# Fused four-layer attention chain: the last layer's PSUM banks are dealt out anew and its second pair is normalised on GpSimd

## The chip, the cores and the metric

The kernel runs on one core of a Trainium2 chip. The metric is the device time of one execution in microseconds (us); lower is better. A program on one core is measured alone; two runs of the kernel before are given, and one execution was taken by the hardware profiler.

## The reference

The input is `x`, 4 images of 64 channels and 16 x 16 positions, so N = 256 tokens each. Four attention layers follow one another. In short:

```python
x = x + attention0(x)                       # 32 query/key channels, biases
x = gamma1 * attention1(x) + x              # 8 query/key channels
x = gamma2 * attention2(x) + x              # 64 query/key channels
# last layer, 8 heads of 8 channels
xn = group_norm(x, 32 groups) * gn_w + gn_b
gfeat = mean(xn over positions) @ gproj_w.T + gproj_b
q, k, v = split(qkv_w @ xn + qkv_b)
k = k + 0.1 * gfeat
attn = softmax(q.T @ k * 8 ** -0.5)          # per image and head, 256 x 256
out = proj_w @ (v @ attn.T) + proj_b + 0.1 * gfeat
x = out + x
```

Everything is in float32.

## The kernel before

Two images stand one above the other on the 128 partitions (a pair), and the two pairs, 0 and 1, are worked on in turn through the first three layers. The program is written by hand for each engine: TensorE (PE) has its list of calls from line 561 on, ScalarE (ACT) from 788, VectorE (DVE) from 1039, GpSimd (POOL) in lines 241 to 284, and semaphores (`wait_ge`, `then_inc`) tie them. Each engine works its list strictly in the order written.

**The last layer** works in 8 units, `u` = 0 to 7: unit u is pair u // 4, image u // 2 % 2 of it, and a group of 4 heads. For each unit these steps run, and their names return in all parts below:

- `stack(u)` (PE, L445, 4 matmuls): puts keys and queries of the group, split into a high and a low part, into `stack_bank`. `stack_copy(u)` (ACT, L762) copies them to SBUF as `QKS`.
- `score3(u, two)` (PE, L465, 4 matmuls for two heads; `two` is 0 or 1): scores with the query on the partitions. `maxima_of(u, two)` (DVE, L990, a reduce over 128 x 1024) takes their maxima.
- `parts_of_maxima(u)` (POOL, L274 and L276) splits the maxima into a high and a low part, `max_rows(u)` (PE, L479, 2 matmuls) turns them into rows, and `add_max_rows(u)` (DVE, L997) adds the rows to the queries, as `QSA`.
- `score_t(u, two)` (PE, L499, 4 matmuls): scores with the key on the partitions, less the maxima. `exps_t(u, two)` (ACT, L769, 128 x 1024) takes the exponents into `E3`.
- `mix3(u)` (PE, L517, 16 matmuls): values times exponents. `o_copy` (ACT or DVE) copies the result, `turn3` (PE, L540) transposes it, `divide3` (DVE, L1021 and L1026) divides by the sums, and at the end, once per pair, `back3` (L551), `ot_copy`, `out3` (L558), `result` and the store.

**PSUM** has 8 banks of 512 float32 a partition. The rows of maxima and the stacks share `stack_bank`, so `stack(u + 2)` waits for `add_max_rows(u)`, and `max_rows(u)` waits for `stack_copy(u + 2)`. `mix_bank` takes `mix3(u)`, even units left and odd units right, and is copied once for two units. `score_t` has two banks for all units up to 5, so each of its calls waits for the exponents of the call ahead of it. `E3` has 2 buffers.

**The second pair's way in:** `statistics(1)`, `group_means(1)` (PE, L410), `group_variance(1)` (DVE, L937 to L940), the root on POOL (L265), `normalise(1)` (DVE, L947 to L953), `project3(1)` (PE, L417 feature, L420 keys, L424 queries), `high_parts(1)` (ACT, L743 and L746), `low_keys(1)` and `low_queries(1)` (DVE, L981 and L975). Its projections lie in banks of which the upper scores need one, so `score3` of units 0 and 1 uses other banks (`score_banks`), and `score3(1, 1)` waits for the bank of `score3(1, 0)`.

`keep_clock(n, bank)` (L293) is n matmuls on zeros, whose result nobody reads.

## Time and profile before

| | us |
|---|---|
| two runs shown | 85.0 and 90.62, median 87.81 |
| the profiled execution's own time | 83.33 |
| its span, first to last instruction | 81.4 |
| span up to the first `stack(0)` | 37.77 |
| PE busy, share of the span | 72.6, 89% |
| DVE busy, share of the span | 52.1, 64% |
| ACT busy, share of the span | 45.6, 56% |
| POOL busy, share of the span | 10.9, 13% |

The span leaves out 1.9 us of the profiled execution's time that lie around it. Busy time of PE is modelled to the end of each matmul, and neighbours overlap, so start times tell more than busy shares. In a timeline row the first number is the start, the second the time until the last instruction of the row has ended; what stands in brackets is the idle time of the engine ahead of it, with what ended it.

### The profile page before, as it was taken

The numbers are of one execution on the slowest core, as the hardware profiler recorded it, in microseconds if no ns is written. First come the engines' busy times: TensorE is split into PE (matmuls) and PEld (weight loads), VectorE is DVE, ScalarE is ACT, GpSimd is POOL, SyncE is SP. The second block draws the span as 40 slices with busy tenths as digits, with TensorE's granted clock in tenths as the row PEclk, the third lists the DMA queues.
The fourth block names the chain that finished last, engine by engine and source line by source line (L and its number), as shares of the span: only waits on it lengthen the run. The fifth ranks groups of instructions, "written<-read, shape, count | busy, mean of one in ns | idle before, by whom it ended". The sixth has DMA issues, their size and how long they took to land.

```text
span 81.4 us, 1647 instructions
## 1 busy us (share of the span) xinstructions
PE 72.6 (89%) x613; PEld 50.3 (62%) x613; DVE 52.1 (64%) x109; ACT 45.6 (56%) x103; POOL 10.9 (13%) x41
## 2 busy tenths in 40 slices
PE   4999988997988999999898988999989989999960
PEld 4777856663467667676676777657656556555730
DVE  1137636595556368758798496997876889656330
ACT  1433986574095639424532883929795875674310
POOL 7976000000000000200022010202012020200000
PEclk9999999999999999999999999999999999999999
DMA  0891000000000000000000000000000000000011
GB/s 12 241 321 42 0 0 0 0 8 0 0 4 0 0 0 0 8 4 0 0 0 0 0 0 0 8 0 0 0 0 0 8 0 0 0 8 0 0 64 64
DMA packets 1304, 1.61 MB, mean 20 GB/s; under 512 B 145, under 2 KB 913, under 8 KB 1297
## 3 DMA queue, kind: packets, MB, share of 16 engines
q1 hardware_dynamic: 1008, 1.38, 5.3%
q10 hardware_dynamic: 288, 0.14, 0.6%
q8 instruction: 5, 0.08, 0.4%
q14 instruction: 3, 0.02, 0.1%
HBM read 1.25 MB, written 0.26 MB: 19 GB/s over the span
## 4 chain that ended last, share of the span: by engine, by line
PE 65%; DVE 14%; ACT 9%; issue 4%; DMA 3%; POOL 1%; DVEq 0%; ACTq 0%
PE PS L517 10%; PE PS L499 8%; PE PS L376 8%; PE PS L402 6%; PE PS L349 4%; PE PS L479 4%; ACT E L769 4%; PE PS L389 4%; DMA W<-pack 3%; PE PS L445 3%; DVE NM L990 3%; PE PS L465 3%; PE PS L293 3%; DVE QSA L997 2%; DVE NM L886 2%
## 5 line engine op out<-in xcount | busy, mean ns | idle before, releaser
L990 DVE TENSOR_REDUCE NM<-PS 128x4 f32<-128x1024 f32 x16 | 19.5, 1222 | 4.0 <-PE PS L465 3.9
L769 ACT ACTIVATE E<-PS 128x1024 f32<-128x1024 f32 x16 | 16.3, 1024 | 8.5 <-PE PS L499 8.1
L725 ACT ACTIVATE E<-PS,NM 128x256 f32<-128x256 f32 x24 | 11.0, 476 | 2.7 <-DVE NM L886 2.7
L293 PE MATMUL PS<-idle 128*128 128x256 f32 x53 | 11.0, 335 | 1.2 <-DVE idle L871 1.2
L886 DVE TENSOR_REDUCE NM<-PS 128x2 f32<-128x512 f32 x12 | 7.6, 686 | 3.4 <-PE PS L376 3.4
L293 PEld LDWEIGHTS PS<-idle 128*128 128x128 f32 x53 | 8.6, 220 | 2.0 <-DVE idle L871 1.2
L499 PE MATMUL PS<-QSA,QKS 32*128 32x256 f32 x64 | 7.7, 322 | 1.1 <-ACT E L769 0.6
L517 PE MATMUL PS<-E,VA 128*32 128x256 f32 x128 | 8.6, 385 | 0.0
L499 PEld LDWEIGHTS PS<-QSA,QKS 32*128 32x128 f32 x64 | 4.9, 183 | 4.8 <-DVE QSA L997 2.9
L762 ACT ACTIVATE QKS<-PS,W 128x512 fp32r<-128x512 f32 x8 | 5.5, 686 | 3.8 <-PE PS L445 3.8
L465 PE MATMUL PS<-QKS 24*128 24x256 f32 x64 | 5.7, 326 | 0.4 <-ACT QKS L762 0.3
L265 POOL TENSOR_TENSOR GM<-GM,half_pow 128x1 f32<-128x1 f32 x2 | 1.1, 552 | 33.5 <-DVE GM L940 33.5
L725 ACT ACTIVATION_READ_ACCUMULATOR E<-PS,NM 128x1 f32 x24 | 5.0, 209 | 0.0
L389 PE MATMUL PS<-W,E 128*128 128x128 f32 x32 | 5.0, 279 | 0.0
L274 POOL CAST AUGW<-NM 128x8 fp32r<-128x8 f32 x8 | 1.6, 197 | 24.2 <-DVE NM L990 24.2
L465 PEld LDWEIGHTS PS<-QKS 24*128 24x128 f32 x64 | 3.6, 183 | 1.9 <-ACT QKS L762 0.8
L517 PEld LDWEIGHTS PS<-E,VA 128*32 128x32 f32 x128 | 3.3, 109 | 2.2 <-ACT E L769 0.2
L997 DVE SCALAR_TENSOR_TENSOR QSA<-PS,W,QKS 128x256 fp32r<-128x256 f32 x8 | 3.8, 480 | 1.3 <-PE PS L479 1.0
L402 PE MATMUL PS<-ET,V 128*64 128x256 f32 x32 | 4.3, 388 | 0.3 <-DVE ET L905 0.3
L376 PE MATMUL PS<-K,Q 32*128 32x256 f32 x32 | 4.3, 394 | 0.0
L389 PEld LDWEIGHTS PS<-W,E 128*128 128x128 f32 x32 | 3.7, 144 | 0.9 <-ACT E L725 0.6
L479 PE MATMUL PS<-ident_r,AUGW 128*128 128x128 f32 x16 | 3.4, 294 | 0.9 <-ACT QKS L762 0.4
(106 smaller groups left out, 116.0 us busy)
## 6 DMA issues: line engine op xcount, KB each, us to landing
W<-pack SPq DMA_DIRECT2D x2, 256.0 KB, 4.3
W<-pack SPq DMA_DIRECT2D x1, 320.0 KB, 4.9
X<-x SPq DMA_DIRECT2D x2, 128.0 KB, 2.6
out<-Y SPq DMA_DIRECT2D x2, 128.0 KB, 1.7
W<-pack ACTq DMA_DIRECT2D x1, 72.0 KB, 2.8
W<-pack ACTq DMA_DIRECT2D x1, 64.0 KB, 2.8
```

The costliest lines, as they stand in the source:

```text
L293: pe.matmul(bank[:, 0:N], idle[:, 0:P], idle[:, :], start=True, stop=True)
L376: mm = pe.matmul(bank[:, half * N:(half + 1) * N], halves(lhs, rows, half), rhs[rows, :], start=True, stop=True)
L389: tp = pe.transpose(bank[:, m * N + n * HALF:m * N + (n + 1) * HALF], E[p][b][:, n, m * HALF:(m + 1) * HALF], ident)
L402: mm = pe.matmul(bank_c[p][b * C:(b + 1) * C, 0:N], lhs[:, m, b * C:(b + 1) * C], rhs[b][:, m, :], start=(m == 0), stop=(m == 1))
L465: mm = pe.matmul(bank[:, at:at + N], QKS[u % 4][rows, 0, half * HALF:(half + 1) * HALF], QKS[u % 4][rows, 1, :], start=True, stop=True)
L479: mm = pe.matmul(stack_bank[:, half * HALF:(half + 1) * HALF], AUGW[u % 2][:, half, :], ident_r[:, :], start=True, stop=True)
L499: mm = pe.matmul(t_of(u, two)[:, at:at + N], QKS[u % 4][rows, 1, m * HALF:(m + 1) * HALF], QSA[u % 2][rows, :], start=True, stop=True)
L517: mm = pe.matmul(mix_of(u)[j * QUAD:(j + 1) * QUAD, :], VA[p][:, m, b, g * HPG + j, :], E3[u % 2][:, j, m, :], start=(m == 0), stop=(m == 1))
L725: e = act.activation(E[p][b][:, half, :], bank[:, half * N:(half + 1) * N], ACT.Exp, bias=NM[p][b][:, half:half + 1], accum_out=SUM[p][:, ...
L769: act.activation(E3[u % 2][:, 2 * two:2 * two + 2, :, :].rearrange("k j m q -> k (j m q)"), t_of(u, two)[:, :], ACT.Exp, scale=float(HD) * ...
L886: dve.tensor_reduce(NM[p][b][:, :], bank.rearrange("r (h c) -> r h c", h=2), AX.X, ALU.max, negate=True).then_inc(maxima[p], 1)
L990: dve.tensor_reduce(to, score_banks(u, two).rearrange("q (j h k) -> q j h k", j=2, h=2), AX.X, ALU.max, negate=True).then_inc(maxima3, 1)
```

## The change

The last layer is rearranged; the computation stays the same.

1. The rows of maxima go to the right half of `mix_bank` (`row_bank`); `mix3(0)` to `mix3(5)` all use its left half, and each is copied by itself (`o_copy(u)`, ACT; units 5 and 6 on DVE). `stack(u)` now waits for `stack_copy(u - 1)` alone. The new ties are `max_rows(u)` after `o_copy(u - 3)`, and `mix3(u)` after `add_max_rows(u + 2)` and `o_copy(u - 1)`.
2. The second pair's projections use `stack_bank`, its means `mix_bank`, its values the left half of `mix_bank`. `score3(u, 0)` always has the lower banks and `score3(u, 1)` the upper.
3. The second pair's normalisation runs on POOL: two small operations (`second_factors`) ahead of `parts_of_maxima(0)`, one small one and the 128 x 256 one behind it. DVE gets a copy of one column in exchange.
4. `E3` has 3 buffers.
5. The orders of PE, ACT and DVE change; `keep_clock` calls fall from 22 to 12 matmuls between `stack(1)` and `score_t(1, 1)`, by one in the tail, and two of them move in the first layer.

```diff
-        E3 = [sb(f"E3{i}", [P, HPG, 2, N]) for i in range(2)]
+        E3 = [sb(f"E3{i}", [P, HPG, 2, N]) for i in range(3)]
...
-        k3_banks = [bank_b[0][:, 0:N], bank_c[1][:, 0:N]]
-        q3_banks = [bank_a[0][:, 0:N], mix_bank[:, 0:N]]
-        v3_banks = [bank_c[0][:, 0:N], bank_d[1][:, N:2 * N]]
+        row_bank = mix_bank[:, N:2 * N]
+        k3_banks = [bank_b[0][:, 0:N], stack_bank[:, 0:N]]
+        q3_banks = [bank_a[0][:, 0:N], stack_bank[:, N:2 * N]]
+        v3_bank = mix_bank[:, 0:N]
+        mean_banks = [stack_bank, mix_bank]
...
+            def second_factors():
+
+                m = GM[1]
+                pool.wait_ge(rstd[1], 1)
+                pool.tensor_tensor(m[:, 4:5], m[:, 3:4], col("gn_w"), ALU.mult)\
+                    .then_inc(second_norm, 1)
+                pool.wait_ge(second_norm, 1)
+                pool.tensor_scalar(m[:, 5:6], m[:, 8:9], m[:, 4:5], col("gn_b"), ALU.mult,
+                                   ALU.subtract).then_inc(second_norm, 1)
...
+                pool.tensor_scalar(m[:, 6:7], MV[1][:, 0:1], m[:, 4:5], m[:, 5:6], ALU.mult,
+                                   ALU.subtract).then_inc(second_norm, 1)
+                pool.tensor_scalar(XN[1][:, :], X[1][:, :], m[:, 4:5], m[:, 5:6], ALU.mult,
+                                   ALU.subtract).then_inc(xn_out[1], 1)
+
             group_rstd(0)
             group_rstd(1)
+            second_factors()
             parts_of_maxima(0)
+            second_normalised()
...
+                    pe.wait_ge(stat[0], 8)
+                else:
+                    pe.wait_ge(second_norm, 3)
+                    pe.wait_ge(stack_out, 4)
+                pe.matmul(mean_banks[p][:, 0:1], w("wg3"), GM[p][:, 6:7], start=True, stop=True)\
                     .then_inc(gfeat_made[p], 1)
                 pe.wait_ge(xn_out[p], 1)
...
-                elif u < 3:
+                else:
                     pe.wait_ge(stack_out, u)
-                else:
-                    pe.wait_ge(aug_out, u - 2)
-                    if u == 3:
-                        keep_clock(2, stack_bank)
+                if u == 4:
+                    pe.wait_ge(q_low[1], 1)
...
                 pe.wait_ge(stack_out, u + 1)
-                if u == 2 and two == 1:
-                    pe.wait_ge(k_low[1], 1)
-                    pe.wait_ge(v_out[1], 4)
-                elif u in (1, 2):
-                    pe.wait_ge(maxima3, 2 * u - 1 + 2 * two if u == 1 else 4)
-                elif u > 2:
+                if u > 0:
                     pe.wait_ge(maxima3, 2 * u - 1 + two)
-                bank = score_banks(u, two)
+                elif two == 1:
+                    pe.wait_ge(x_new[1], 3)
+                bank = score_bank(two)
...
-                if u + 2 < UNITS:
-                    pe.wait_ge(stack_out, u + 3)
-                else:
-                    pe.wait_ge(aug_out, u)
-                    pe.wait_ge(on_out, 1)
+                if u == 1:
+                    pe.wait_ge(stat[1], 8)
+                elif u == 2:
+                    pe.wait_ge(v_out[1], 4)
+                elif u > 2:
+                    pe.wait_ge(o_out, u - 2)
...
-                if u in (2, 4):
-                    pe.wait_ge(o_out, u // 2)
+                if u < 6:
+                    pe.wait_ge(aug_out, u + 3)
+                if 0 < u < 6:
+                    pe.wait_ge(o_out, u)
...
             project(0, 0)
-            keep_clock(3, bank_d[0])
             project(0, 1)
             score(0, 0)
+            keep_clock(2, bank_d[0])
             score(0, 1)
             values(0, X[0], 0)
             values(0, X[1], 1)
 
-            keep_clock(3, bank_d[0])
+            keep_clock(4, bank_d[0])
             turn(0, 0, 0)
...
-            keep_clock(4, bank_c[1])
+            keep_clock(4, bank_b[1])
             score3(1, 0)
             stack(2)
-            keep_clock(6, bank_c[1])
+            keep_clock(6, bank_b[1])
+            score3(1, 1)
             max_rows(0)
-            keep_clock(4, bank_c[1])
+            stack(3)
+            keep_clock(2, bank_b[1])
 
             score_t(0, 0)
+            score3(2, 0)
             project3(1)
-            score3(1, 1)
+            score3(2, 1)
             score_t(0, 1)
+            max_rows(1)
             values(3, XN[1], 1)
-            stack(3)
-            score3(2, 0)
-            max_rows(1)
-            pe.wait_ge(q_low[1], 1)
-            keep_clock(4, mix_bank)
 
             score_t(1, 0)
-            score3(2, 1)
+            score3(3, 0)
+            score3(3, 1)
+            max_rows(2)
             stack(4)
-            keep_clock(2, mix_bank)
...
                 act.wait_ge(k_made[p], 1)
-                act.wait_ge(stat[p], 9)
+                act.wait_ge(stat[p], (9, 7)[p])
+                if p == 1:
+                    act.wait_ge(q_made[1], 4)
...
-                if u >= 2:
-                    act.wait_ge(mixed3, u - 1)
+                if u >= 3:
+                    act.wait_ge(mixed3, u - 2)
...
+            def o_copy(u):
+
+                act.wait_ge(mixed3, u + 1)
+                if u >= 4:
+                    act.wait_ge(turned3, u // 2 - 1)
+                act.activation(OS[u // 2 % 2][:, u % 2, :], mix_of(u), ACT.Copy).then_inc(o_out, 1)
...
+                if p == 1:
+                    dve.tensor_copy(m[:, 8:9], mean_banks[1][:, 0:1]).then_inc(stat[1], 1)
...
             def add_max_rows(u):
                 dve.wait_ge(aug_made, u + 1)
+                if u == 1:
+                    dve.wait_ge(v_made[1], 4)
                 if u >= 2:
                     dve.wait_ge(scores_t, 2 * u - 2)
-                dve.scalar_tensor_tensor(QSA[u % 2][:, :], stack_bank[:, 0:N], col("minus_ones_rows"),
+                dve.scalar_tensor_tensor(QSA[u % 2][:, :], row_bank, col("minus_ones_rows"),
                                          QKS[u % 4][:, 0, :].bitcast(f32), ALU.add, ALU.add)\
...
+            def o_copy_v(u):
+
+                dve.wait_ge(mixed3, u + 1)
+                dve.wait_ge(turned3, u // 2 - 1)
+                dve.tensor_copy(OS[u // 2 % 2][:, u % 2, :], mix_of(u)).then_inc(o_out_v, 1)
...
             maxima_of(0, 1)
-            normalise(1)
+            maxima_of(1, 0)
             add_max_rows(0)
 
-            maxima_of(1, 0)
+            maxima_of(1, 1)
             global_feature(1)
-            maxima_of(1, 1)
+            maxima_of(2, 0)
+            maxima_of(2, 1)
+            add_max_rows(1)
+
             low_keys(1)
             low_queries(1)
-            add_max_rows(1)
-
-            maxima_of(2, 0)
...
-            divide3(0, (0, 1), 1)
             maxima_of(7, 0)
             add_max_rows(6)
 
             maxima_of(7, 1)
-            o_copy2()
+            divide3(0, (0, 1), 1)
             add_max_rows(7)
 
             divide3(1, (0, 1), 2)
-            o_copy3()
+            o_copy_v(5)
+            o_copy_v(6)
             divide3(2, (0, 1), 3)
             divide3(3, (0,), 4)
```

**PE, the second pair's way in.** Names: `KH`, `KL`, `QH`, `QL` with `sel` are `stack`, `QKS` alone `score3`, `QSA,QKS` `score_t`, `ident_r,AUGW` `max_rows`, `GM,W` and `XN,W` `project3` (last of its rows: values), `E,VA` `mix3`, `idle` `keep_clock`. Before, from `stack(3)` to `score_t(1, 0)`:

```order
L445 MATMUL PS<-KH,sel_kh 128x256
L445 MATMUL PS<-KL,sel_kl 128x256
L445 MATMUL PS<-QH,sel_qh 128x256
L445 MATMUL PS<-QL,sel_ql 128x256
L465 MATMUL PS<-QKS 128x256 [waits maxima3,stack_out]
L465 MATMUL PS<-QKS 128x256 x3
L479 MATMUL PS<-ident_r,AUGW 128x128 [waits stack_out,max_parts]
L479 MATMUL PS<-ident_r,AUGW 128x128
L293 MATMUL PS<-idle 128x256 [waits q_low1]
L293 MATMUL PS<-idle 128x256 x3
L499 MATMUL PS<-QSA,QKS 128x256 [waits exps3,aug_out]
L499 MATMUL PS<-QSA,QKS 128x256 x3
```

And now, `stack(3)`, `keep_clock(2)` and `score_t(0, 0)` first:

```order
L468 MATMUL PS<-KH,sel_kh 128x256 [waits stack_out]
L468 MATMUL PS<-KL,sel_kl 128x256
L468 MATMUL PS<-QH,sel_qh 128x256
L468 MATMUL PS<-QL,sel_ql 128x256
L315 MATMUL PS<-idle 128x256 x2
L520 MATMUL PS<-QSA,QKS 128x256 [waits turned_out11,turned_out1,aug_out]
L520 MATMUL PS<-QSA,QKS 128x256 x3
L485 MATMUL PS<-QKS 128x256 [waits maxima3,stack_out]
```

and from `score_t(0, 1)` to `score_t(1, 0)`:

```order
L520 MATMUL PS<-QSA,QKS 128x256 [waits exps3,aug_out]
L520 MATMUL PS<-QSA,QKS 128x256 x3
L500 MATMUL PS<-ident_r,AUGW 128x128 [waits stat1,max_parts]
L500 MATMUL PS<-ident_r,AUGW 128x128
L328 MATMUL PS<-W,XN 128x128 [waits stat1]
L328 MATMUL PS<-W,XN 128x128
L520 MATMUL PS<-QSA,QKS 128x256 [waits exps3,aug_out]
L520 MATMUL PS<-QSA,QKS 128x256 x3
```

`stack(3)` has moved ahead of `score_t(0, 0)`, `score3(2, 0)` ahead of the projections, and between `max_rows(1)` and `score_t(1, 0)` there are no zero matmuls.

**PE, one steady unit.** Before, from `score3(4, 1)` to the first two rows of `stack(6)`:

```order
L465 MATMUL PS<-QKS 128x256 [waits maxima3,stack_out]
L465 MATMUL PS<-QKS 128x256 x3
L499 MATMUL PS<-QSA,QKS 128x256 [waits exps3,aug_out]
L499 MATMUL PS<-QSA,QKS 128x256 x3
L479 MATMUL PS<-ident_r,AUGW 128x128 [waits stack_out,max_parts]
L479 MATMUL PS<-ident_r,AUGW 128x128
L517 MATMUL PS<-E,VA 32x256 [waits v_out0,exps3]
L517 MATMUL PS<-E,VA 32x256 x7
L499 MATMUL PS<-QSA,QKS 128x256 [waits exps3,aug_out]
L499 MATMUL PS<-QSA,QKS 128x256 x3
L445 MATMUL PS<-KH,sel_kh 128x256 [waits aug_out]
L445 MATMUL PS<-KL,sel_kl 128x256
```

Now, from `max_rows(3)` to `score_t(3, 0)`:

```order
L500 MATMUL PS<-ident_r,AUGW 128x128 [waits o_out,max_parts]
L500 MATMUL PS<-ident_r,AUGW 128x128
L468 MATMUL PS<-KH,sel_kh 128x256 [waits stack_out]
L468 MATMUL PS<-KL,sel_kl 128x256
L468 MATMUL PS<-QH,sel_qh 128x256
L468 MATMUL PS<-QL,sel_ql 128x256
L520 MATMUL PS<-QSA,QKS 128x256 [waits exps3,aug_out]
L520 MATMUL PS<-QSA,QKS 128x256 x3
L538 MATMUL PS<-E,VA 32x256 [waits aug_out,o_out,v_out0,exps3]
L538 MATMUL PS<-E,VA 32x256 x7
L520 MATMUL PS<-QSA,QKS 128x256 [waits exps3,aug_out]
L520 MATMUL PS<-QSA,QKS 128x256 x3
```

`stack(5)` and `max_rows(3)` have changed places around the scores, `max_rows` stands ahead of the second `score_t`, and `mix3` waits for `aug_out` and `o_out`.

**DVE, the second pair's way in**, from `maxima_of(0, 1)` to the first two maxima of unit 2 (TENSOR_REDUCE is `maxima_of`, QSA is `add_max_rows`). Before:

```order
L990 TENSOR_REDUCE NM<-PS 128x2x2 [waits scores3,stat1]
L947 TENSOR_TENSOR GM<-GM,W 128x1 [waits rstd1]
L948 SCALAR_TENSOR_TENSOR GM<-PS,GM,W 128x1 [waits stat1]
L951 SCALAR_TENSOR_TENSOR GM<-MV,GM 128x1 [waits stat1]
L953 TENSOR_SCALAR XN<-X,GM 128x256
L997 SCALAR_TENSOR_TENSOR QSA<-PS,W,QKS 128x256 [waits aug_made]
L990 TENSOR_REDUCE NM<-PS 128x2x2 [waits scores3]
L969 SCALAR_TENSOR_TENSOR GM<-PS,feature_bias 128x1 [waits gfeat_made1]
L969 SCALAR_TENSOR_TENSOR GM<-PS,feature_bias 128x1
L990 TENSOR_REDUCE NM<-PS 128x2x2 [waits scores3]
L981 SCALAR_TENSOR_TENSOR KL<-PS,GM,KH 128x256 [waits k_high1]
L975 SCALAR_TENSOR_TENSOR QL<-PS,W,QH 128x256 [waits q_high1]
```

Now:

```order
L1016 TENSOR_REDUCE NM<-PS 128x2x2 [waits scores3,stat1]
L1016 TENSOR_REDUCE NM<-PS 128x2x2 [waits scores3]
L1025 SCALAR_TENSOR_TENSOR QSA<-PS,W,QKS 128x256 [waits aug_made]
L1016 TENSOR_REDUCE NM<-PS 128x2x2 [waits scores3]
L993 SCALAR_TENSOR_TENSOR GM<-PS,feature_bias 128x1 [waits gfeat_made1]
L993 SCALAR_TENSOR_TENSOR GM<-PS,feature_bias 128x1
L1016 TENSOR_REDUCE NM<-PS 128x2x2 [waits max_parts,scores3] x2
L1025 SCALAR_TENSOR_TENSOR QSA<-PS,W,QKS 128x256 [waits v_made1,aug_made]
L1007 SCALAR_TENSOR_TENSOR KL<-PS,GM,KH 128x256 [waits q_high1,k_high1]
L999 SCALAR_TENSOR_TENSOR QL<-PS,W,QH 128x256 [waits q_high1]
L1016 TENSOR_REDUCE NM<-PS 128x2x2 [waits max_parts,scores3]
L1025 SCALAR_TENSOR_TENSOR QSA<-PS,W,QKS 128x256 [waits scores_t,aug_made]
```

The four operations of `normalise(1)` are gone, `maxima_of(1, 0)` stands ahead of `add_max_rows(0)`, and `KL` and `QL` stand behind `add_max_rows(1)`.

## Rows read from the trace of the kernel before

**Rows 1.** Busy time by engine in the steady stretch: busy us (instructions) in order

```profile
core 0: us, PE busy (x) PEld busy (x) DVE busy (x) ACT busy (x) POOL busy (x), PEclk, DMA share, GB/s
...
54.35:68.91 14.56, 13.79 (x152) 8.75 (x152) 11.84 (x16) 10.90 (x13) 1.64 (x8) 1.00 0.01 1
```

**Rows 2.** Waits in the same stretch: us in total, times, longest

```profile
DVE NM L990 <- PE PS L465: 2.3, 3, 0.9
```

**Rows 3.** Timeline, one steady unit, from `score_t(4, 0)` to `score_t(5, 0)`

```profile
61.69 0.50 PE L499 MATMUL PS<-QSA,QKS 32*128 32x256 f32 x4
...
62.23 1.03 ACT L769 ACTIVATE E<-PS 128x1024 f32<-128x1024 f32 x1 [0.90 <-PE PS L499]
...
62.78 0.51 PE L465 MATMUL PS<-QKS 24*128 24x256 f32 x8
63.15 0.68 ACT L762 ACTIVATE QKS<-PS,W 128x512 fp32r<-128x512 f32 x1
63.33 1.23 DVE L990 TENSOR_REDUCE NM<-PS 128x4 f32<-128x1024 f32 x1 [0.92 <-PE PS L465]
...
63.98 0.41 PE L479 MATMUL PS<-ident_r,AUGW 128*128 128x128 f32 x2
...
64.32 1.07 PE L517 MATMUL PS<-E,VA 128*32 128x256 f32 x16
64.47 0.47 DVE L997 SCALAR_TENSOR_TENSOR QSA<-PS,W,QKS 128x256 fp32r<-128x256 f32 x1
64.86 1.22 DVE L990 TENSOR_REDUCE NM<-PS 128x4 f32<-128x1024 f32 x1
...
65.32 0.50 PE L499 MATMUL PS<-QSA,QKS 32*128 32x256 f32 x4
```

**Rows 4.** Timeline, the second pair's way in, up to `score_t(2, 0)`

```profile
39.73 0.39 PE L445 MATMUL PS<-KH,sel_kh 128*128 128x256 f32 x1
...
40.51 0.69 ACT L762 ACTIVATE QKS<-PS,W 128x512 fp32r<-128x512 f32 x1 [1.00 <-PE PS L445]
...
41.55 1.23 DVE L990 TENSOR_REDUCE NM<-PS 128x4 f32<-128x1024 f32 x1
...
43.26 0.41 DVE L953 TENSOR_SCALAR XN<-X,GM 128x256 f32<-128x256 f32 x1
...
43.86 0.48 DVE L997 SCALAR_TENSOR_TENSOR QSA<-PS,W,QKS 128x256 fp32r<-128x256 f32 x1 [0.19 <-PE PS L479]
...
44.40 0.50 PE L499 MATMUL PS<-QSA,QKS 32*128 32x256 f32 x4
...
45.39 0.22 DVE L969 SCALAR_TENSOR_TENSOR GM<-PS,feature_bias 128x1 f32<-128x1 f32 x2
...
46.12 0.50 PE L465 MATMUL PS<-QKS 24*128 24x256 f32 x4
...
50.06 0.39 PE L499 MATMUL PS<-QSA,QKS 32*128 32x256 f32 x2
...
50.17 0.39 PE L465 MATMUL PS<-QKS 24*128 24x256 f32 x2
...
53.81 0.48 DVE L997 SCALAR_TENSOR_TENSOR QSA<-PS,W,QKS 128x256 fp32r<-128x256 f32 x1
...
54.35 0.50 PE L499 MATMUL PS<-QSA,QKS 32*128 32x256 f32 x4
```

**Rows 5.** Timeline, operations of GpSimd

```profile
3.16 0.53 POOL L248 MEMSET sel_qh<- 128x512 f32 x1
...
34.05 0.55 POOL L265 TENSOR_TENSOR GM<-GM,half_pow 128x1 f32<-128x1 f32 x1 [26.54 <-DVE GM L940]
...
43.12 0.21 POOL L276 TENSOR_TENSOR AUGW<-NM,AUGW 128x8 fp32r<-128x8 f32 x1
```

**Rows 6.** Timeline, `score_t(7, 0)` with `score_t(7, 1)`, and `mix3(7)`

```profile
71.78 0.77 PE L499 MATMUL PS<-QSA,QKS 32*128 32x256 f32 x8
...
74.47 1.07 PE L517 MATMUL PS<-E,VA 128*32 128x256 f32 x16
```

**Rows 7.** Timeline, the opening on PE

```profile
4.25 1.07 PE L293 MATMUL PS<-idle 128*128 128x256 f32 x3
...
5.68 2.00 PE L376 MATMUL PS<-K,Q 32*128 32x256 f32 x16
```

121 lines of the change are left out of this document (52 added, 69 removed).

## Prediction

> **What bounds the kernel now.** I read the busy shares of the steady stretch first, then its waits, then the timeline of one unit, and only then the second pair's way in, where the change cuts deepest. The stretch from `score_t(2, 0)` to `score_t(6, 0)`, 54.35 to 68.91, holds four equal units, so a unit takes 14.56 / 4 = 3.64 us. PE is busy for 13.79 of it [rows 1]; DVE waits for PE's scores, 2.3 us in 3 times, and not the other way round [rows 2]. One unit shows why [rows 3]: `score_t(4, 0)` starts at 61.69, its exponents at 62.23, the stack copy at 63.15 and ends at 63.83, `max_rows(5)` starts 0.15 later, `mix3(3)` at 64.32, and behind it, in PE's order, the next unit's `score_t` at 65.32. That is 0.54 + 0.92 + 0.68 + 0.15 + 0.34 + 1.00 = 3.63: a ring over PE and ACT, held together by `stack_bank`, in which `max_rows` waits for the copy. Anything shorter must break it at that place.
>
> The way in is looser [rows 4]. From `score_t(0, 0)` at 44.40 to `score_t(2, 0)` at 54.35 pass 9.95 us for two units, 2.67 more than two steady ones. DVE spends its time up to 43.67 on the second pair's normalisation, `score3(1, 1)` starts only at 46.12, since it needs the bank of `score3(1, 0)` and stands behind the projections, and `score_t(1, 0)` comes at 50.06.
>
> **The way in after the change.** I place the instructions one behind the other, with the spacings of the rows. DVE's added copy of one column I take at 0.1; the nearest rows are the two one-column operations at 45.39, 0.22 together [rows 4], so its bounds are 0 and 0.2.
> - `maxima_of(0, 1)` moves from 41.55 to 41.65. One maxima follows another at 1.14 (63.33 to 64.47, [rows 3]), so `maxima_of(1, 0)` runs from 42.79 to 44.0, in the time that the normalisation had. `add_max_rows(0)` starts at 43.96 instead of 43.86, and `score_t(0, 0)` at 44.50 instead of 44.40.
> - `maxima_of(1, 1)` follows 0.39 behind that QSA (64.47 to 64.86, [rows 3]): 44.35 to 45.58. Its scores have their own bank and are long made.
> - `stack(3)` stands ahead of `score_t(0, 0)` now, at about 43.73; its copy starts 0.78 later (39.73 to 40.51, [rows 4]), ends at 45.2, and the projections, which need the bank, start at 45.35. PE reaches them at 44.50 + 0.43 + 0.43 = 45.36, so this new wait costs nothing.
> - The feature's two small DVE operations come 0.56 behind that matmul (0.99 from `score_t(0, 0)` to them less its 0.43, [rows 4]): 45.92 to 46.25. Then `maxima_of(2, 0)` and `(2, 1)`, to 48.6, QSA(1) at 48.53, and `score_t(1, 0)` 0.54 later (53.81 to 54.35, [rows 4]), at 49.07. That is 0.99 earlier than now.
> - KL and QL take DVE to 49.8, `maxima_of(3, 0)` can start 0.55 behind its scores (62.78 to 63.33, [rows 3]), at 50.05, and QSA(2) at 51.19. `mix3(0)` has the new wait for QSA(2): 51.73. With 1.0 for the mix (64.32 to 65.32, [rows 3]) `score_t(2, 0)` starts at 52.74, **1.61 earlier** than 54.35.
>
> **GpSimd's part.** The root ends at about 42.25; two one-column operations at 0.21 each, the price of a 128 x 8 one at 43.12 [rows 5], with 0.07 ahead of each, end at 42.8, and `parts_of_maxima(0)` cannot start before 42.95. The cover is 0.15. Behind it, from 43.5, come one small operation and the 128 x 256 one. No row shows such an operation on this engine. A fill of 512 columns takes 0.53 [rows 5], which would make 0.27 for 256; the 128 x 8 subtraction at 0.21, if all of it went by the column, would make 6.7. Those are the ends. I take 0.6, near the fill, since eight columns cannot be what makes 0.21 when 512 cost 0.53. XN is then ready at 44.3, 1.3 before the keys' matmul at 45.6. This part costs nothing as long as that cover of 1.3 holds.
>
> **The steady units.** Two rings can bind. The first is the old one with `max_rows` and `stack` in the other order: `score_t` 0.43 and `score3` 0.44 on PE, `max_rows` 0.25, `stack` to its copy 0.78, the copy at most 0.68, exponents 1.02, and 0.14 to the next `score_t`, 3.74 by these upper prices; a stack behind a full-height matmul and a copy that the exponents overlap take 0.08 and 0.09 off, which gives 3.57. The second is new: `score_t` 0.43, `score3` to its maxima 0.55, 1.14 to QSA, 0.54 to `mix3`, mix 1.0: 3.66 [rows 3, 4]. So a unit takes 3.66, against 3.64 now: the wait of `max_rows` for the stack copy goes, and the wait of `mix3` for QSA, which stands behind a whole maxima on DVE, takes its place. The separate copies lie under this: a copy starts about 0.13 behind the next `score_t` and must be out of ACT's way when that one's exponents are due, 0.54 behind its start. Four units give back 0.1, so `score_t(6, 0)` starts 1.5 earlier, at 67.4.
>
> **The tail.** With `score_t(5, 0)` at 63.72 the last maxima end at 67.45, QSA(7) ends 1.6 later at 69.0, and `score_t(7, 0)` starts at 69.1, where it now starts at 71.78 [rows 6]. Most of that is lent: `mix3(5)` has moved behind it, so `score_t(7, 1)` starts at 70.5 and `mix3(6)` at 70.95. From `mix3(6)` to `mix3(7)` the work is as before, 1.99, so `mix3(7)` starts at 72.94 instead of 74.47 [rows 6], 1.53 earlier. What follows is unchanged.
>
> **The opening.** Three zero matmuls at 4.25 go, so the first scores no longer start at 5.68 behind them but when ACT's query copy is done, 0.24 earlier [rows 7]. Two come in behind these scores and one more ahead of the transposes, and the transposes of the first image wait for PE. I take 0.1 of gain, with 0 and 0.24 as ends.
>
> **Sum:** 1.53 + 0.1 = 1.6 us off the profiled execution's 83.33: **81.7**, 2.0% less. The two runs shown are 85.0 and 90.62, so executions of one kernel lie 1.7 to 7.3 above the profiled one, which nothing in the profile explains. The mean of the three is 86.3; the same 1.6 off it gives **84.7**, my number for the runs.
>
> **Rivals.**
>
> *A, the unit gets shorter.* If `mix3` finds QSA made, since maxima start sooner than I place them, the ring of `score_t` and exponents alone is left: 2 x (0.54 + 1.02 + 0.14) = 3.40. Four units at 0.24 less than now and not 0.02 more bring 1.04 on top: 2.65 off in all, 83.7 for the runs. For it: the spacings on DVE are from a stretch in which DVE waited. Against it: the 1.14 + 0.54 stand in the rows. Chance 0.2.
>
> *B, the unit gets longer and eats the gain.* The copy of one unit's mix now stands between exponents every time. If it holds ACT back 0.2 in each of five units, 1.0 is gone: 0.6 off, 85.7. The same would come from PE's own order. The rows show `score3` of the upper heads starting at 50.17 between the halves of `score_t` at 50.06 [rows 4], so a matmul for other rows of the array doesn't wait for the one ahead, and I let `score3(u, 1)` run inside `score3(u, 0)`. The Trainium skill, "TensorE: Matmul & The Clock Gate", Part 3, says that matmuls start and end in strict program order; by that rule each unit's first ring is 0.22 longer, 3.79 instead of 3.57, and binds. Here the row disagrees with the rule. In sum by that ring: 4 x 0.13 = 0.5 less gain. Chance of B 0.14.
>
> *C, slower: GpSimd holds up the second pair.* The place is XN, which `project3(1)` waits for, with all of PE behind it. Up to 0.6 + 1.3 = 1.9 us for that one operation nothing happens; beyond it every microsecond moves the rest. It breaks even at 3.5, is slower by 2% from 5.2 on, and at the upper end of 6.7 it costs 4.8 - 1.6 = 3.2 us: 89.5 for the runs. The same holds for a stall in the two operations ahead of `parts_of_maxima(0)`, whose cover is only 0.15 and whose break-even is 1.75. Against it: the root of the first pair, the first of its kind, takes 0.55 [rows 5], with no delay ahead of it; only a two-operation scale has never run here. The Trainium skill, "GPSIMD Engine Reference", 2.1, says that the first call of a freshly loaded function pays about 6 us that no instruction shows; by that page this would be 4 us slower than before. No row here shows such a load at a first call. Chance 0.12.
>
> **Chances and range.** The forecast, 1.0 to 2.2 off, has 0.54. A measurement of this kernel can tell about 2%, 1.7 us, from no change, and my sum lies on that line: 0.25 of the forecast falls above it, 0.29 below. With A faster 0.45; with B same 0.43; with C slower 0.12. The range takes in A's lower end on the quiet scale (83.33 - 2.2 = 81.1), and above the forecast on the noisy one up to 88.5, where C begins to matter.
>
> **What would show it.** Right: `score_t(1, 0)` near 49.1 and `score_t(2, 0)` near 52.7; a unit of 3.6 to 3.7 with `mix3` waiting for QSA and `max_rows` for nothing; XN on GpSimd under 1 us; `mix3(7)` near 72.9. Wrong: `mix3` waiting for a copy, or PE's L417 or L420 (their new lines) waiting for GpSimd; a gap on GpSimd behind the root; `score_t(2, 0)` early and the end not, which would mean that the steady ring is longer than 3.66.

## The result and the profile after

| us | before | after |
|---|---|---|
| median of the runs | 85.1 (83.16 to 90.8, 10 runs) | 82.12 (81.79 to 86.19, 11 runs) |
| ratio of undisturbed executions | 1 | 0.9815, 95% interval 0.9752 to 0.9878 |
| time and span of an undisturbed execution | 83.3 and 81.4 | 82.0 and 79.8 |
| units: `score_t(2, 0)` to `score_t(6, 0)`, divided by 4 | 3.64 | 3.66 |

Undisturbed are the executions within 1.5% of the fastest one of their kernel, and the ratio compares these alone.

The change takes 1.85% off. The interval holds 2%, so whether it is more or less than 2% isn't told apart. The profiled execution of after took 85.96 with a span of 83.8, and not 82.0 and 79.8 as undisturbed: TensorE ran its first matmuls at half pace for 8.7 us longer than in the profile of before (until 13.7 and not 5.0), which moves everything behind them by about 4 us. It changes nothing else: in the profile of e3 below, at full pace from 5.5 us, `stack(0)` stands at 38.09 and every later start within 0.01 of those here. So times behind the first `stack(0)` are counted from it here (37.77 in before, 41.95 in after).

Starts from `stack(0)`, read from the timelines of the two profiles:

| us from `stack(0)` | before | predicted | after |
|---|---|---|---|
| `score_t(0, 0)` | 6.63 | 6.73 | 6.94 |
| `score_t(1, 0)` | 12.29 | 11.30 | 11.16 |
| `score_t(2, 0)` | 16.58 | 14.97 | 14.70 |
| `score_t(6, 0)` | 31.14 | 29.6 | 29.34 |
| `mix3(7)` | 36.70 | 35.17 | 34.89 |
| end | 43.64 | 42.1 | 41.84 |

1.88 us are won up to `score_t(2, 0)`, four units give back 0.08, and the tail adds nothing: 1.80. The spans differ by 1.6, so 0.2 of it is lost ahead of `stack(0)`. The times differ by 1.3 alone: outside the span lie 1.9 us before and 2.2 after.

Timeline of after, DVE in the second pair's way in (answers to [rows 4]):

```profile
45.22 0.15 DVE L959 COPY GM<-PS 128x1 f32<-128x1 f32 x1
...
45.79 2.36 DVE L1016 TENSOR_REDUCE NM<-PS 128x4 f32<-128x1024 f32 x2
48.24 0.48 DVE L1025 SCALAR_TENSOR_TENSOR QSA<-PS,W,QKS 128x256 fp32r<-128x256 f32 x1
48.64 1.22 DVE L1016 TENSOR_REDUCE NM<-PS 128x4 f32<-128x1024 f32 x1
49.98 0.22 DVE L993 SCALAR_TENSOR_TENSOR GM<-PS,feature_bias 128x1 f32<-128x1 f32 x2
50.12 2.49 DVE L1016 TENSOR_REDUCE NM<-PS 128x4 f32<-128x1024 f32 x2
52.57 0.48 DVE L1025 SCALAR_TENSOR_TENSOR QSA<-PS,W,QKS 128x256 fp32r<-128x256 f32 x1
52.97 0.48 DVE L1007 SCALAR_TENSOR_TENSOR KL<-PS,GM,KH 128x256 fp32r<-128x256 f32 x1
53.36 0.48 DVE L999 SCALAR_TENSOR_TENSOR QL<-PS,W,QH 128x256 fp32r<-128x256 f32 x1
53.89 1.23 DVE L1016 TENSOR_REDUCE NM<-PS 128x4 f32<-128x1024 f32 x1
```

No row has an idle time in brackets: from 45.22 to 55.1 one operation follows the other, six maxima among them. DVE is what bounds this stretch now.

GpSimd in the same stretch (answers to [rows 5]):

```profile
45.83 0.55 POOL L266 TENSOR_TENSOR GM<-GM,half_pow 128x1 f32<-128x1 f32 x1 [7.04 <-DVE GM L964]
46.46 0.19 POOL L285 TENSOR_TENSOR GM<-GM,W 128x1 f32<-128x1 f32 x1
46.76 0.38 POOL L288 TENSOR_SCALAR GM<-GM,W 128x1 f32<-128x1 f32 x1
47.09 0.20 POOL L275 CAST AUGW<-NM 128x8 fp32r<-128x8 f32 x1
47.37 0.21 POOL L277 TENSOR_TENSOR AUGW<-NM,AUGW 128x8 fp32r<-128x8 f32 x1
47.56 0.37 POOL L295 TENSOR_SCALAR GM<-MV,GM 128x1 f32<-128x1 f32 x1
47.91 1.25 POOL L297 TENSOR_SCALAR XN<-X,GM 128x256 f32<-128x256 f32 x1
```

XN takes 1.25 and ends at 49.16. PE, in the same stretch, reaches its reader at 49.81 and without a wait:

```profile
48.89 0.50 PE L520 MATMUL PS<-QSA,QKS 32*128 32x256 f32 x4
49.23 0.39 PE L485 MATMUL PS<-QKS 24*128 24x256 f32 x4
49.59 0.35 PE L444 MATMUL PS<-GM,W 128*128 128x1 f32 x2
49.81 0.68 PE L447 MATMUL PS<-XN,W 128*128 128x256 f32 x2
...
53.11 0.50 PE L520 MATMUL PS<-QSA,QKS 32*128 32x256 f32 x4 [0.66 <-DVE QSA L1025]
```

Then the steady stretch, `score_t(2, 0)` to `score_t(6, 0)`, by engine (columns of [rows 1]) and by its waits (columns of [rows 2]):

```profile
56.65:71.29 14.64, 12.48 (x157) 8.38 (x154) 11.13 (x13) 11.48 (x15) 1.70 (x9) 1.00 0.00 1
```

```profile
DVE NM L1016 <- PE PS L485: 3.5, 4, 0.9
...
PE PS L538 <- DVE QSA L1025: 1.8, 4, 0.4
ACT E L789 <- PE PS L520: 0.7, 1, 0.7
```

PE is busy for 12.48 of 14.64, where it had 13.79 of 14.56 [rows 1], and still the unit is not shorter: `mix3` (L538) now waits 0.4 in each unit for QSA, and DVE waits for PE's scores up to 0.9 in each. The two hold each other up in a ring. One unit, in the timeline of after, lines of three engines put in order of time:

```profile
56.65 0.39 PE L520 MATMUL PS<-QSA,QKS 32*128 32x256 f32 x2
56.78 0.39 ACT L798 ACTIVATE OS<-PS 128x256 f32<-128x256 f32 x1 [0.40 <-PE PS L538]
56.79 0.38 PE L485 MATMUL PS<-QKS 24*128 24x256 f32 x2
56.88 0.28 PE L520 MATMUL PS<-QSA,QKS 32*128 32x256 f32 x2
...
57.20 1.03 ACT L789 ACTIVATE E<-PS 128x1024 f32<-128x1024 f32 x1
...
57.44 1.23 DVE L1016 TENSOR_REDUCE NM<-PS 128x4 f32<-128x1024 f32 x1 [0.80 <-PE PS L485]
58.58 0.47 DVE L1025 SCALAR_TENSOR_TENSOR QSA<-PS,W,QKS 128x256 fp32r<-128x256 f32 x1
...
59.31 1.07 PE L538 MATMUL PS<-E,VA 128*32 128x256 f32 x16 [0.44 <-DVE QSA L1025]
60.31 0.39 PE L520 MATMUL PS<-QSA,QKS 32*128 32x256 f32 x2
```

0.79 from `score_t` to the maxima, 1.14 to QSA, 0.73 to the mix, 1.00 to the next `score_t`: 3.66.

### The profile page after: what moved, and what is told of

It reads as the page before. It is cut to its first block, busy times and chain, and to the rows that moved or that the text cites. A ratio compares the mean times of both kernels' runs of the same rounds, so it can differ in the third digit from the quotient of the medians.

```text
span 83.8 us, 1638 instructions
## 1 busy us (share of the span) xinstructions
PE 73.3 (88%) x602; PEld 51.1 (61%) x602; DVE 51.0 (61%) x106; ACT 46.7 (56%) x106; POOL 13.0 (15%) x45
## 2 busy tenths in 40 slices
DMA packets 1303, 1.61 MB, mean 19 GB/s; under 512 B 144, under 2 KB 912, under 8 KB 1296
## 3 DMA queue, kind: packets, MB, share of 16 engines
HBM read 1.25 MB, written 0.26 MB: 18 GB/s over the span
## 4 chain that ended last, share of the span: by engine, by line
PE 67%; DVE 14%; issue 10%; ACT 5%; DVEq 0%
PE PS L398 10%; PE PS L538 10%; PE PS L315 7%; PE PS L424 6%; PE PS L371 5%; PE PS L520 5%; PE PS L485 4%; DVE QSA L1025 4%; PE PS L411 4%; PE PS L468 3%; PE PS L328 2%; DVE NM L907 2%; ACT E L741 2%; PE PS L354 2%; PE PS L561 2%
## 5 line engine op out<-in xcount | busy, mean ns | idle before, releaser
L538 PE MATMUL PS<-E,VA 128*32 128x256 f32 x128 | 8.6, 384 | 2.1 <-DVE QSA L1025 2.1
L315 PE MATMUL PS<-idle 128*128 128x256 f32 x42 | 9.2, 354 | 1.2 <-DVE idle L892 1.2
L315 PEld LDWEIGHTS PS<-idle 128*128 128x128 f32 x42 | 7.2, 238 | 2.4 <-issue 1.2
L520 PE MATMUL PS<-QSA,QKS 32*128 32x256 f32 x64 | 7.4, 322 | 1.3 <-DVE QSA L1025 0.8
L520 PEld LDWEIGHTS PS<-QSA,QKS 32*128 32x128 f32 x64 | 4.7, 183 | 5.2 <-issue 3.9
L538 PEld LDWEIGHTS PS<-E,VA 128*32 128x32 f32 x128 | 3.8, 109 | 4.5 <-issue 3.1
L398 PE MATMUL PS<-K,Q 32*128 32x256 f32 x32 | 6.4, 535 | 0.0
L485 PE MATMUL PS<-QKS 24*128 24x256 f32 x64 | 5.8, 307 | 0.4 <-ACT QKS L782 0.3
L926 DVE COPY ET<-PS 128x512 f32<-128x512 f32 x4 | 2.8, 692 | 3.5 <-PE PS L411 3.4
L398 PEld LDWEIGHTS PS<-K,Q 32*128 32x128 f32 x32 | 3.7, 252 | 1.9 <-issue 0.8
L798 ACT ACTIVATE OS<-PS 128x256 f32<-128x256 f32 x6 | 2.3, 384 | 4.4 <-PE PS L538 4.4
L485 PEld LDWEIGHTS PS<-QKS 24*128 24x128 f32 x64 | 3.9, 184 | 1.3 <-ACT QKS L782 0.8
```

Of the source, the lines that this page charges most:

```text
L315: pe.matmul(bank[:, 0:N], idle[:, 0:P], idle[:, :], start=True, stop=True)
L398: mm = pe.matmul(bank[:, half * N:(half + 1) * N], halves(lhs, rows, half), rhs[rows, :], start=True, stop=True)
L485: mm = pe.matmul(bank[:, at:at + N], QKS[u % 4][rows, 0, half * HALF:(half + 1) * HALF], QKS[u % 4][rows, 1, :], start=True, stop=True)
L520: mm = pe.matmul(t_of(u, two)[:, at:at + N], QKS[u % 4][rows, 1, m * HALF:(m + 1) * HALF], QSA[u % 2][rows, :], start=True, stop=True)
L538: mm = pe.matmul(mix_of(u)[j * QUAD:(j + 1) * QUAD, :], VA[p][:, m, b, g * HPG + j, :], E3[u % 3][:, j, m, :], start=(m == 0), stop=(m == 1))
```

## The experiments

Each is the changed kernel with one edit, but for e7, which starts from the kernel before. Starts are from `stack(0)` of each profile, unless said otherwise, and stand against the column "after" above.

**e1: normalisation back on DVE.**

```diff
-            second_factors()
             parts_of_maxima(0)
-            second_normalised()
...
             maxima_of(0, 1)
+            normalise_second()
             maxima_of(1, 0)
```

> The changed kernel with the second pair's normalisation back on DVE, between maxima_of(0, 1) and maxima_of(1, 0); all else as changed. Theory 1 (the gain is made by the early scores of unit 1 and the stacks that no longer wait; GpSimd's part only keeps DVE free): DVE is held 0.98 us more ahead of maxima_of(1, 0), of which 0.4 lies in a time when it would wait for the projections anyway; score_t(1, 0) and all behind it come about 0.55 us later than in the changed kernel, so about 1.1 to 1.3 of the 1.6 us gain stay. Theory 2 (GpSimd's part is the gain): nearly all of the 1.6 us is lost, score_t(1, 0) comes 12.3 us behind stack(0), as in the kernel before.

Undisturbed executions 82.38 and 82.44, spans 80.6 and 80.7 against 79.8; `score_t(0, 0)` at 7.65 and `score_t(1, 0)` at 11.87, 0.71 later each, nearer to the 0.55 of theory 1 than to theory 2. So GpSimd's part is worth 0.7 us by the starts and 0.8 to 0.9 by the spans, but only 0.4 of the time: outside the span lie 1.8 us here and 2.2 in after. In the profiled execution (84.84) the clock fell as well, which the windows of this kernel show in the third column from the end (columns of [rows 1]):

```profile
45.00:52.50 7.50, 5.82 (x52) 4.35 (x51) 7.39 (x13) 5.67 (x9) 0.82 (x4) 1.00 0.00 0
52.50:59.40 6.90, 6.88 (x54) 4.11 (x54) 3.76 (x4) 3.87 (x5) 0.82 (x4) 0.51 0.01 2
```

PE had been busy for 5.82 of 7.50 (up to the fall 5.87 of 7.57; after, at the same distance from `stack(0)`, has 6.50 of 7.57), and then ran for 6.8 us at the lower of its two levels. The unit from `score_t(2, 0)` to `score_t(3, 0)` took 5.20 there, and 3.65 later on.

**e2: XN computed twice on GpSimd,** to measure its cover.

```diff
+                pool.tensor_scalar(XN[1][:, :], X[1][:, :], m[:, 4:5], m[:, 5:6], ALU.mult,
+                                   ALU.subtract).then_inc(second_norm, 1)
+                pool.wait_ge(second_norm, 4)
                 pool.tensor_scalar(XN[1][:, :], X[1][:, :], m[:, 4:5], m[:, 5:6], ALU.mult,
                                    ALU.subtract).then_inc(xn_out[1], 1)
```

> The changed kernel with XN computed twice on GpSimd, one after the other, so that this operation costs 1.25 us more there than the 1.25 us the trace of the changed kernel shows. Theory 1 (XN has a cover of about 0.65 us ahead of the keys' matmul): the projections wait for GpSimd about 0.6 us, and score_t(1, 0) comes 0.3 to 0.6 us later than in the changed kernel. Theory 2 (GpSimd is already what project3(1) waits for): everything from the projections on comes the whole 1.25 us later.

Timeline of this kernel, GpSimd:

```profile
47.65 1.25 POOL L297 TENSOR_SCALAR XN<-X,GM 128x256 f32<-128x256 f32 x1
49.00 1.25 POOL L300 TENSOR_SCALAR XN<-X,GM 128x256 f32<-128x256 f32 x1
```

The second one adds 49.00 - 47.65 = 1.35, and PE now waits for it ahead of the keys' matmuls:

```profile
50.30 0.70 PE L450 MATMUL PS<-XN,W 128*128 128x256 f32 x2 [0.64 <-POOL XN L300]
```

`score_t(1, 0)` came at 11.97, 0.81 later, which is more than the 0.3 to 0.6 of theory 1, and the end 0.81 later too; the undisturbed execution took 82.83, span 80.8 instead of 79.8. So of XN's cover about 0.5 was left (1.35 - 0.81), and what goes beyond it delays the rest. This is the place that rival C named; that every further microsecond would do the same is its claim, and one added length can't show it.

**e8: the scores of the next unit back behind the projections.**

```diff
-            score3(1, 1)
             max_rows(0)
...
             score_t(0, 0)
-            score3(2, 0)
             project3(1)
-            score3(2, 1)
+            score3(1, 1)
+            score3(2, 0)
             score_t(0, 1)
             max_rows(1)
+            score3(2, 1)
```

> The changed kernel with only score3(1, 1), score3(2, 0) and score3(2, 1) moved back in PE's order: (1, 1) and (2, 0) behind the projections and (2, 1) behind max_rows(1), as before the change; banks, GpSimd's part and all other orders as changed. Theory 1: this undoes what makes the gain; maxima_of(1, 1) starts only behind the projections, score_t(1, 0) comes about 13.5 us behind stack(0) instead of 11.2, and the run is about 2.1 us longer than the changed kernel, so no faster than the kernel before. Theory 2 (banks and GpSimd's part make the gain, the order of these scores does not): within 0.5 us of the changed kernel.

All four executions lay between 88.29 and 93.43. In the profiled one, the fastest, the clock fell in the way in:

```profile
37.84:48.70 10.86, 8.67 (x72) 6.90 (x70) 7.59 (x17) 4.18 (x7) 3.27 (x8) 1.00 0.00 0
48.70:62.30 13.60, 12.63 (x85) 8.67 (x86) 8.95 (x11) 7.85 (x11) 1.45 (x7) 0.50 0.01 1
```

`score_t(1, 0)` is 3.24 later (2.3 by theory 1), but 3.5 us of the way to it ran at 0.50. Up to 48.7 the clock was full, and there the order's cost shows by itself, in `maxima_of(1, 1)`:

```profile
47.17 1.23 DVE L1016 TENSOR_REDUCE NM<-PS 128x4 f32<-128x1024 f32 x1 [2.67 <-PE PS L485]
```

It starts 9.33 behind `stack(0)`, where after has it at 6.69 (48.64, in the rows of DVE above): 2.64 later at full clock. DVE had no idle time in after from there to QSA(1), so QSA(1) and `score_t(1, 0)` move with it. That is more than the whole gain of 1.80: without the early scores nothing of it is left. The further cost of the other moved calls, and the 2.1 us of the whole run, can't be told from that of the clock.

**e4: QSA ahead of the maxima on DVE,** so that the mix doesn't wait behind one. Four such pairs changed places:

```diff
-            maxima_of(4, 0)
-            add_max_rows(3)
 
+            add_max_rows(3)
+            maxima_of(4, 0)
             maxima_of(4, 1)
```

> The changed kernel with DVE's order in the steady units changed: add_max_rows(u) ahead of both maxima of unit u + 1 instead of between them. Theory 1 (a unit is now the ring score_t, score3, maxima, QSA, mix3 of 3.66 us, and QSA behind a maxima is why mix3 waits): the wait of mix3 for QSA goes, but DVE now waits for the rows in every unit, and the ring of two maxima, GpSimd's split, max_rows and QSA becomes the longest at 3.83 us; the run is 0.9 to 1.0 us longer than the changed kernel and max_rows waits for GpSimd. Theory 2 (the unit is bound by PE and ACT, and mix3's wait for QSA covers nothing): the unit falls to 3.4 to 3.57 us and the run gets 0.4 to 1.0 us shorter.

The profiled execution: 82.71, span 80.5. Its units are 3.42, 3.82, 3.83 and 3.64, the end is 0.69 later. Its waits from `score_t(2, 0)` to `score_t(6, 0)`:

```profile
DVE QSA L1025 <- PE PS L500: 4.4, 4, 1.2
```

DVE now stands idle in front of QSA, waiting for `max_rows`, for 1.1 in each unit, while the maxima that it could do lie behind QSA in its list. The wait of the mix is gone and a longer one is there, with the unit of 3.83 that theory 1 gave. So the ring through DVE is real, and the changed kernel's order on DVE is the better one.

**e3: two E3 buffers instead of three.**

```diff
-        E3 = [sb(f"E3{i}", [P, HPG, 2, N]) for i in range(3)]
+        E3 = [sb(f"E3{i}", [P, HPG, 2, N]) for i in range(2)]
```

> The changed kernel with two exponent buffers instead of three: exps_t(u) waits for mix3(u - 2) instead of mix3(u - 3). Theory 1: mix3(u - 2) ends on PE just ahead of score_t(u, 0), and the exponents start 0.54 us behind that, so the wait is always over; the same time within 0.2 us, the unit stays at 3.66. Theory 2 (the third buffer is what keeps ACT running while mix3 waits for QSA): the exponents of a unit start 0.1 to 0.4 us later, 0.5 to 2 us in all.

82.05 and 82.11, span 79.9; every start within 0.01 of after's. The third buffer is worth nothing.

**e5: the first half of the next scores ahead of `score_t`** in each unit, so that DVE's maxima start earlier (the same pair of lines for units 3 to 5, and `score3(4, 0)` ahead of `mix3(0)`):

```diff
-            score_t(3, 0)
             score3(5, 0)
+            score_t(3, 0)
             score3(5, 1)
```

> The changed kernel with score3(u + 2, 0) moved ahead in PE's order: score3(4, 0) ahead of mix3(0), and for u = 3 to 5 score3(u + 2, 0) ahead of score_t(u, 0). Theory 1 (the unit is the ring score_t, score3, maxima, QSA, mix3): without the 0.43 of score_t in it the ring is 3.2 and the next longest binds, 3.53 to 3.57 us a unit over ACT and PE; 0.3 is lost once at score3(4, 0), three units win 0.1 each, so the run is 0.0 to 0.3 us shorter than the changed kernel, and mix3's wait for QSA shrinks. Theory 2 (something else holds the unit at 3.66): unit unchanged, run 0.3 us longer.

81.28 and 81.32 at best, spans 79.1 and 79.2, against 81.79 and 79.6 of after. The profiled execution (82.41) ran at a granted clock of 0.97 in the mean, since it fell from 52.0 on for 3.4 us; behind that stretch its units were 3.49, 3.42 and 3.34, shorter than the 3.53 to 3.57 of theory 1.

**e9: more zero matmuls in the opening.**

```diff
-            keep_clock(9, bank_d[0])
+            keep_clock(11, bank_d[0])
...
             project(0, 1)
+            keep_clock(2, bank_d[0])
             score(0, 0)
```

> The changed kernel with 11 instead of 9 zero matmuls ahead of the first projection and 2 more between project(0, 1) and score(0, 0), so that PE is never idle from 1.2 us to the first scores. Theory 1 (in the profile of the changed kernel PE runs at half pace up to 13.7 us of the span because the stretch ahead of 5 us is not full enough; the profile of the kernel before had full pace from 5.0 us): full pace from 5.0 us in all or nearly all executions, median near 82.0. Theory 2 (what the first 5 us hold does not decide it): about half of the executions still 4 us longer, as with the changed kernel, in which 5 of 13 were.

81.98 to 84.19 in four executions, `stack(0)` at 38.47 of the span in the profiled one, with full pace from 5.6 us, not the 5.0 of theory 1. None lay as high as the 86 of after, but after has executions of both kinds, and four are too few. Inconclusive for the half pace; the added matmuls cost 0.2 to 0.4 (81.98 against 81.79, both at best; 38.47 against e3's 38.09).

**e10: the 12 zero matmuls of the way in left out.**

```diff
-            keep_clock(4, bank_b[1])
             score3(1, 0)
             stack(2)
-            keep_clock(6, bank_b[1])
...
-            keep_clock(2, bank_b[1])
```

> The changed kernel without its 12 zero matmuls in the second pair's way in. They lie in times when PE waits, so without a change of the clock nothing gets later, and max_rows(0) or the stacks may start up to 0.1 us earlier. Theory 1 (their worth is that PE stays at the full clock through the way in): the granted clock falls to 0.5 for 7 to 14 us behind stack(0) in some or most executions, as it did in the profiles of e1_norm_dve and e8_late_scores, and those take 1.5 to 4 us longer. Theory 2 (the changed way in is dense enough without them): same time within 0.3 us in all.

90.63 to 97.1. The profiled execution (92.44), by windows:

```profile
38.29:45.00 6.71, 5.25 (x39) 4.30 (x38) 5.65 (x13) 2.34 (x4) 2.55 (x7) 0.88 0.00 0
45.00:75.00 30.00, 29.34 (x198) 19.64 (x197) 16.53 (x22) 16.79 (x23) 2.99 (x13) 0.51 0.00 1
```

The clock falls at 43.4, inside the first window. Up to there PE was busy for 3.76 of 5.14 us, where after has 4.72 of 5.14. It stays at the lower level for 30.7 us, though PE's rows are busy for 29.34 of the 30.00 in the second window; a unit takes 5.31 at this level. Against the profile of e3, whose opening ended at much the same time (5.5 us there, 5.9 here), the span is 10.4 us longer (90.3 to 79.9), 0.34 for each us at the lower level. So twelve matmuls on zeros, 1.99 us of PE's time in after (0.72, 0.87 and 0.40), were worth 10 us in this execution. The two quickest (90.63 and 90.68, 8.6 above after) had a mean clock of 0.923 in a span of 88.5, thus 13.6 us at the lower level. At 0.34 a us, an estimate, that makes 4.6; the other 4 us are what a long half pace in the opening costs, which the missing matmuls needn't have brought. Neither was traced. That the missing matmuls make the clock fall shows in all four executions, at mean clocks of 0.82 to 0.92; of after's thirteen, one is under 0.998.

**e6 and e7: the opening by itself.** e6 puts its zero matmuls where the kernel before had them; e7 is the kernel before with the new places.

```diff
             project(0, 0)
+            keep_clock(3, bank_d[0])
             project(0, 1)
             score(0, 0)
-            keep_clock(2, bank_d[0])
...
-            keep_clock(4, bank_d[0])
+            keep_clock(3, bank_d[0])
```

> The changed kernel with the zero matmuls of the first layer where they were before (three between the two projections, three ahead of turn(0, 0, 0)). Theory 1: their new places lost what is missing between the 1.80 us gained behind stack(0) and the 1.6 us of the spans: an undisturbed span of 79.5 to 79.6 instead of 79.8, time 81.7, the first stack(0) near 37.75. Theory 2 (the prediction's sentence on the opening, 0 to 0.24 gained by the new places): span 79.8 to 80.0, stack(0) near 38.0 to 38.2.

> The kernel before with the zero matmuls of the first layer in their new places and nothing else changed. Theory 1: first stack(0) 0.2 to 0.3 later than 37.77, an undisturbed time of 83.4 to 83.6. Theory 2: 83.1 to 83.3. Both: no execution under 83.0, and some far above it, since this part leaves the second pair's way in as it was, where the clock fell in executions of the kernel before.

e6: 81.33 at best, span 79.2, and 81.74 and 82.26 beside it, against 81.79 at best; ratio to before 0.98 (0.9676 to 0.9924), not to be told from after's. Neither theory fits: its best span is under the 79.5 of theory 1, and its `stack(0)`, at 38.11, is theory 2's. In its profiled execution (83.09) the clock fell for 3.4 us from 50.2 on, in a way in that is after's word for word, and its highest execution took 95.92 at a mean clock of 0.83. e7: ratio 1.0568 (1.0434 to 1.0703), no execution under 87.6, `stack(0)` at 41.74 in the profiled one (88.51). That was in neither theory. Its opening on PE:

```profile
3.52 2.04 PE L349 MATMUL PS<-X,W 128*128 128x256 f32 x4
5.50 2.08 PE L376 MATMUL PS<-K,Q 32*128 32x256 f32 x8
7.50 0.80 PE L293 MATMUL PS<-idle 128*128 128x256 f32 x2
8.23 2.08 PE L376 MATMUL PS<-K,Q 32*128 32x256 f32 x8
10.24 2.08 PE L306 MATMUL PS<-W,X 128*128 128x128 f32 x8
```

against that of e6:

```profile
4.20 1.20 PE L315 MATMUL PS<-idle 128*128 128x256 f32 x3
5.20 0.89 PE L371 MATMUL PS<-X,W 128*128 128x256 f32 x2
6.02 2.00 PE L398 MATMUL PS<-K,Q 32*128 32x256 f32 x16
```

Eight score matmuls take 2.08 in e7, and sixteen 2.00 in e6: half the pace, and that until 13.3, where in before it was over at 5.0. The three matmuls that were taken out are those that filled the time between 4.2 and 5.3.

**e11: e5's order with the old opening.** The edits are those of e5 and e6 together.

> The earlier scores of e5 together with the old opening of e6. If both gains are what they seem (e5's best executions 81.3 against 82.0, the opening 0.2), the undisturbed time is 81.0 to 81.1 and the span 78.9. If e5's gain stands for nothing but a good execution, 81.7 to 81.9.

80.97 and 80.98 at best, span 78.8; ratio to before 0.9761 (0.9645 to 0.9878). Its profiled execution at full clock (81.82, span 79.7, the rise of the clock at 6.6) has `score_t(u, 0)` at 15.02, 18.52, 21.94, 25.35 and 28.69 for u from 2 to 6, a mean unit of 3.42, and its end 0.64 before after's. In its waits from 56 to 68 `mix3` doesn't appear; what is there of PE, DVE and ACT:

```profile
DVE NM L1016 <- PE PS L485: 2.3, 3, 1.0
ACT E L789 <- PE PS L520: 1.8, 5, 0.7
...
PE PS L520 <- ACT E L789: 0.8, 4, 0.3
```

Its best executions are 0.8 us under after's; the intervals of the two ratios overlap, so it is the rows, not the times, that show the shorter unit. One execution took 93.48 at a mean clock of 0.81.

## Why the prediction was right, step by step

**The sum.** 1.53 and 0.1 were predicted, 1.80 less 0.2 measured in the span: 1.6 by both, from terms that were off and cancelled: 0.27 more was won behind `stack(0)`, and the opening lost 0.2 where the sum has a gain of 0.1. That the two sums agree is luck. In time it is 1.3 (82.0 where the sum has 81.7), since the part outside the span grew by 0.3. In e1, without GpSimd's part, it did not grow (1.7 to 1.8), and in e3, without the third buffer, it did (82.11 to 79.9), as in all other kernels with GpSimd's part (2.0 to 2.3); what it consists of stays open.

**The number for the runs.** 84.7 is 2.6 above the median of 82.12. The step that failed is the 3 us that it adds to the sum: the mean of three executions of before, with 90.62 among them, stood in for a median, and it was carried over to a kernel that behaves differently. The medians differ by 3.0 and the undisturbed executions by 1.3. The median of before, 85.1, lies among its executions of 84.37 to 85.2. For those ten the clock isn't known, but in other sets of runs the executions of this kernel from 85.06 to 85.26 have a mean granted clock of 0.98, which is 3.4 us at the lower level, and those near 90.8 one of 0.885; after has one at 0.979 (83.35) and none lower. None of these was traced, so where the clock fell there isn't shown. In e1, e8 and e10 it fell in the way in, where PE has less to do than in after. In e5 and e6 it fell in the way in as well, with PE as busy up to there as in after (e6: 10.99 of 12.06 us, after 10.98). So the change makes this rarer at most, and how much rarer isn't measured.

**The way in.** Predicted for `score_t(2, 0)` 1.61, measured 1.88. The step that was off is `maxima_of(3, 0)`: it was placed 0.55 behind scores that follow a whole `score_t(1, 0)`, 0.98 in all from its start, and it started 0.78 behind it (53.11 to 53.89), directly behind KL and QL on DVE and without a wait, since these scores run between the halves. This is 0.20 of the 0.27; QSA(1), predicted 10.76 from `stack(0)`, came at 10.62, which is 0.14, and `mix3(0)` gave back 0.08, 0.62 behind QSA(2) and not 0.54. `score_t(0, 0)` was 0.2 later than placed, 0.65 behind its QSA and not 0.54, and this didn't matter, because DVE had its next maxima already. Of the gain 0.7 hangs on GpSimd's part (e1), and all of it on the early scores (e8, 2.64 at full clock); the two overlap and are not parts of one sum.

One reading of the rows was off without harm: from 63.33 to 64.47 a maxima is followed by QSA, not by another maxima. But two maxima in a row stand as far apart (2.36 for two of 1.22).

**The copy of a column** starts 0.06 ahead of the next operation (45.22 to 45.28): taken at 0.1, right.

**GpSimd.** XN was taken at 0.6 "near the fill" and is 1.25, twice that and above the 1 us that was to be a sign of being right; the fill reads nothing and has no arithmetic, and was the wrong neighbour. The one-column scales with two operations are 0.38 and 0.37, not 0.21, the plain product 0.19. The bounds of 0.27 and 6.7 held it. The cover of 1.3 was computed with 0.6 behind it, thus 1.9 in all: by the trace XN ended 0.65 before its reader (49.16 to 49.81), and e2 measured about 0.5. So "costs nothing" was right with less to spare. Ahead of `parts_of_maxima(0)` nothing was left of the 0.15: the factors end at 47.14, and the parts start at 47.09, overlapping. They start 0.07 behind the maxima all the same, as before (0.06), so nothing was lost there.

**Rival C** is out by size, not by place. The Trainium skill, "GPSIMD Engine Reference", 2.1, has a first call of a freshly loaded function pay some 6 us; here the first such scale (L288) started 0.11 behind the end of the product, and no gap of microseconds stands there, so the trace does not show it.

**The unit.** 3.66 as predicted, with the predicted holder, `mix3` waiting for QSA. But two of the four terms were wrong and cancelled: `score_t` and scores to the maxima 0.79 instead of 0.98, since they interleave, and QSA to `mix3` 0.73 instead of 0.54. The 0.54 was that of a `score_t` behind QSA. e4 shows the ring's other side, and e5 and e11 break it.

**Rival A** (3.40) was right in what lies under the ring: with the scores earlier, the unit is 3.34 to 3.50, and exponents and `score_t` wait only for each other. The changed kernel doesn't get there.

**Rival B** is out. The copy (`OS`, 0.39 at 56.78) ends before the exponents at 57.20, which start 0.55 behind their `score_t`. For the other half of B, the rows at 56.65, 56.79 and 56.88 show matmuls of L485 starting between those of L520. The Trainium skill, "TensorE: Matmul & The Clock Gate", Part 3, says that matmuls start and end in strict program order; in these rows they don't, and a ring of 3.79 didn't come.

**The opening** has the wrong sign. Predicted was 0 to 0.24 of gain for scores that start sooner. In e6 and e11, with the old places, `stack(0)` stands at 38.11 and 38.46 with full pace from 5.8 and 6.6; in e3, with the new ones, at 38.09 with full pace from 5.5; in before at 37.77 from 5.0. At 0.42 us a us (38.46 - 38.11 over 0.83), e3 with the old places would be at 37.97: the new ones cost about 0.1, an estimate, and by the same line, run on below 5 us, e1, e4, e5 and e8, with full pace from 4.2 to 4.8, would give 0.3 to 0.4. The 0.2 lost in the undisturbed execution lies between.

What weighs more wasn't in the prediction at all: of the nine profiles with the new places and no further zero matmuls in the opening three (after, e2, e7) ran at half pace until 13.3 to 13.7, of the three with the old ones none.

In executions without a trace, its sign would be a span some 4 us longer at a mean granted clock of 1.00. Five of after's thirteen look so, the profiled one among them, and none of the twelve of e6 and e11 (of e6's 95.92, at 0.831, it can't be told). But before has it with the old places too: three executions from 87.14 to 87.39 in one set of seven, and one of 87.39 among the eleven run beside e7. Of the six of e7 five lie 3.3 to 4.5 us above executions of before at a like clock; the sixth (90.93 at 0.885) doesn't, since before has 90.66 and 91.16 at this clock. So under the kernel before the new places bring the long half pace on more often, five of six against one of eleven, and are not its only cause; for the changed kernel it is not settled how often they do, and what decides it in a single execution stays open.

## What to carry to other kernels

A wait that is removed pays only up to the next ring: write down the ring that is left with all its terms, and measure whether the item that now ends last could be issued earlier (e5), before adding buffers (e3). An idle engine takes over a chain of small operations at no cost in the span as long as its end lies before the reader, so bound its price by an operation with the same number of arithmetic steps, not by a fill. And don't count zero matmuls as waste in a stretch with idle time of TensorE: look at the granted clock of every trace, and at the time of eight equal matmuls in the opening, before taking one away.

## What the runs showed of the hardware

- The 128 x 256 scale with two operations and a column for each takes 1.25 us on GpSimd, 0.41 on DVE [rows 4]; 128 x 1 takes 0.38. The maxima on DVE beside it took 1.22, as elsewhere.
- The granted clock fell from the upper of its levels (2.4 GHz) to the lower (1.2 GHz) in the way in of e1 (6.8 us), e5 and e6 (3.4 each), e8 (13.7) and e10 (30.7), and among the units of e7 (3.4); in e10 it stayed low through 16 us of steady units (58.2 to 74.1) in which PE was busy nearly all the time. A unit then takes 5.2 to 5.3 instead of 3.66, since PE binds.
- At the start of the program matmuls run at half pace, for 4.2 to 6.6 us of the span or for 13.3 to 13.7. The row of windows shows 1.00 there in both cases: what tells them apart is the time of the matmuls, eight scores in 2.08 or in 1.13. The long case costs about 4 us (spans of 83.8 and 79.8 in after). Traced it is with the new opening alone; executions that look like it, some 4 us more of span at a granted clock of 1.00, occur with the old one too.
- Between the time and the span lie 2.0 to 2.3 us in the kernels with the four added operations on GpSimd, 1.7 to 1.9 in those without (before, e1, e7). Why is not shown.
